# Row numbers by block, the first expert's weights split during the choice of tokens, a signal per gathered tile, and halved down units

## What was changed

Row numbers are worked out for one block of 512 slots at a time, two blocks ahead, in every block's step, where they were worked out for all four blocks of an expert in one step. The load of the first expert's weights, the split of them (ScalarE and GpSimd) and the list of slot numbers go into `choose_tokens`; the weights' buffers are therefore made outside both stages. Each gathered tile has a semaphore of its own, on which its transposes wait. Each unit's gate and up products signal by themselves, not once per pair. In `shared_expert` the second of two down units, where one unit follows in the next stage, is cut in two halves, the second half going to that next stage; the count is written as float16 and summed with a float16 matrix.

```diff
-        first.then_inc(self.pair_mm, 1)
-        second.then_inc(self.pair_mm, 1)
-
-    def down(self, pe, u, wd):
+            first.then_inc(self.pair_mm, 1)
+            second.then_inc(self.pair_mm, 1)
+
+    def down(self, pe, u, wd, tiles=range(TILES)):
...
-        for t in range(TILES):
+        for t in tiles:
...
-        last.then_inc(self.down_mm, 1)
+        if tiles[-1] == TILES - 1:
+            last.then_inc(self.down_mm, 1)
...
-        act.wait_ge(self.pair_mm, 2 * (u // 2 + 1))
+        act.wait_ge(self.pair_mm, 2 * u + 2)
...
-        dve.wait_ge(self.pair_mm, 2 * (u // 2 + 1))
+        dve.wait_ge(self.pair_mm, 2 * u + 2)
...
+    ALL, FIRST, SECOND = range(TILES), range(TILES // 2), range(TILES // 2, TILES)
+    shares = [[(u, ALL) for u in ready] for ready in downs]
+    for now, then in zip(shares, shares[1:]):
+        if len(now) == 2 and len(then) == 1:
+            held = now.pop()[0]
+            now.append((held, FIRST))
+            then.insert(0, (held, SECOND))
...
-        count = m.sb("count", [P, 2], F32)
+        count, same16 = m.sb("count", [P, 2], F16), m.sb("same16", [P, P], F16)
...
+            nc.vector.tensor_copy(same16[:], small[:, 0:P])
             nc.vector.tensor_copy(same[:], small[:, 0:P]).then_inc(same_done, 1)
...
-                        last = pe.matmul(small[:, 0:1], same[:], count[:, half:half + 1], start=half == 0, stop=half == 1)
+                        last = pe.matmul(small[:, 0:1], same16[:], count[:, half:half + 1], start=half == 0, stop=half == 1)
...
-                for u in downs[p]:
-                    ff.down(pe, u, w["sd"])
+                for u, tiles in shares[p]:
+                    ff.down(pe, u, w["sd"], tiles)
...
+def load_expert(nc, sp, weights, ring, wgu_dram, wd_dram, e, landed):
+
+    nat = weights["nat"][:, ring]
+    main = wgu_dram[e].rearrange("j d f -> d j f")
+    sp.dma_start(nat[:, :, 0], main[0:P]).then_inc(landed, 16)
+    sp.dma_start(nat[0:REST, :, 1], main[P:D]).then_inc(landed, 16)
+    sp.dma_start(nat[REST:P, :, 1], main[P:D]).then_inc(landed, 16)
+    sp.dma_start(weights["nat_d"][:, ring], wd_dram[e].rearrange("(f p) d -> p f d", p=P)).then_inc(landed, 16)
...
+        weights_in, weights_hi, weights_lo = m.sem("weights_in"), m.sem("weights_hi"), m.sem("weights_lo")
+        wgu, wd, nat, nat_d = (weights[x][:, 0] for x in ("wgu", "wd", "nat", "nat_d"))
...
+        @block.sync
+        def _(sp):
+            load_expert(nc, sp, weights, 0, wgu_dram, wd_dram, 0, weights_in)
...
+            nc.gpsimd.iota(weights["slots"][:], pattern=[[1, cap]], base=0, channel_multiplier=0,
+                           allow_small_or_imprecise_dtypes=True)
+            pool.wait_ge(weights_hi, 1)
+            for j in range(2):
+                nc.gpsimd.tensor_tensor(wgu[:, j, 2:4], nat[:, j], wgu[:, j, 0:2], ALU.subtract).then_inc(weights_lo, 1)
+            pool.wait_ge(weights_hi, 2)
+            nc.gpsimd.tensor_tensor(wd[:, :, 1], nat_d, wd[:, :, 0], ALU.subtract).then_inc(weights_lo, 1)
...
+            act.wait_ge(weights_in, 64)
+            nc.scalar.activation(wgu[:, :, 0:2], nat, ACT.Copy, scale=SPLIT)
+            nc.scalar.activation(nat, nat, ACT.Copy, scale=SPLIT).then_inc(weights_hi, 1)
+            nc.scalar.activation(wd[:, :, 0], nat_d, ACT.Copy, scale=SPLIT)
+            nc.scalar.activation(nat_d, nat_d, ACT.Copy, scale=SPLIT).then_inc(weights_hi, 1)
...
             def load(t):
-                if t.live(n) and t.slot(per) == 0:
+                if t.live(n) and t.c > 0 and t.slot(per) == 0:
                     ring = t.slot(PERIOD) // per
-                    need(sp, w_lo, t.use(per, PARTS, -PARTS))
...
+                    need(sp, w_lo, t.use(per, PARTS, -2 * PARTS))
+                    load_expert(nc, sp, weights, ring, wgu_dram, wd_dram, expert(t), nat_in[ring])
...
-                    sp.wait_ge(got[a], t.use(2, 16 * TILES, 16 * TILES))
-                    need(sp, ff.pair_mm, t.times(nf, -nf))
+                    need(sp, ff.pair_mm, t.times(2 * nf, -2 * nf))
                     for s in range(TILES):
+                        sp.wait_ge(got[a * TILES + s], t.use(2, 16, 16))
                         words = rows[:, a, s, 0:ROWS // 2].bitcast(F16)
...
-            nc.gpsimd.iota(slots[:], pattern=[[1, cap]], base=0, channel_multiplier=0,
-                           allow_small_or_imprecise_dtypes=True).then_inc(set_up, 1)
...
-                    a, q = t.slot(2), t.slot(per)
-                    if q == 0:
-                        need(pool, kept, t.use(per, SHARES, SHARES))
+                    a = t.slot(2)
+                    pool.wait_ge(ids_done, t.times(1, 1))
                     need(pool, chunks_in[a], t.use(2, TURNED))
                     need(pool, score_done, t.times(1, -1))
                     for s in range(TILES):
...
                             out=rows[:, a, s, :], out_offset=None, in_=pack_dram,
-                            in_offset=bass.IndirectOffsetOnAxis(ap=ids[:, t.slot(PERIOD) // per, z:z + 1], axis=0)
-                        ).then_inc(got[a], 16)
+                            in_offset=bass.IndirectOffsetOnAxis(ap=ids_of(t, s), axis=0)
+                        ).then_inc(got[a * TILES + s], 16)
...
-                if not t.live(n) or which >= len(pieces[t.slot(per)]):
+                if not t.live(n) or t.c < per or which >= len(pieces[t.slot(per)]):
...
-            def prepare_ids(i, part):
-
-                t = i.back(-LEAD)
-                if not t.live(n) or t.slot(per) != 0:
-                    return
-                if part == 0:
+            def limits_of(t):
+
+                if t.live(n) and t.slot(per) == 0:
+                    need(dve, rows_mm, t.times(1))
                     nc.vector.tensor_copy(limits[0:NT, 0:1], column(before, t)[0:NT])
                     nc.vector.tensor_copy(limits[0:NT, 1:2], column(upto, t)[0:NT]).then_inc(limits_done, 1)
                     dve.wait_ge(limits_done, t.use(per, 1, 1))
-                    need(dve, ids_mm, t.use(per, 1, 0))
                     mine = counts[0:NT, t.c // per, :]
                     nc.vector.tensor_scalar(reach[0:NT, :], mine, limits[0:NT, 0:1], None, ALU.add).then_inc(reach_done, 1)
-                elif part <= 4:
-                    cols = slice((part - 1) * 512, part * 512)
+
+            def own_slots(t):
+
+                if t.live(n):
+                    cols = slots_of(t)
+                    need(dve, ids_mm, t.times(1, 1 - per))
                     nc.vector.tensor_scalar(past[0:NT, cols], slots[0:NT, cols], limits[0:NT, 1:2], None,
                                             ALU.is_ge).then_inc(past_done, 1)
-                    dve.wait_ge(past_done, t.use(per, 4, part))
+                    dve.wait_ge(past_done, t.times(1, 1))
                     nc.vector.scalar_tensor_tensor(out=own[0:NT, cols], in0=slots[0:NT, cols], scalar=limits[0:NT, 0:1],
                                                    in1=past[0:NT, cols], op0=ALU.is_ge, op1=ALU.subtract).then_inc(own_done, 1)
 
-            def job(t, kind, what, share):
-                parity = t.slot(PERIOD) // per
-                if kind == "rows":
-                    dve.wait_ge(rows_mm, t.use(per, 4, what + 1))
-                    cols = slice(what * 512, (what + 1) * 512)
-                    nc.vector.tensor_tensor(earlier[:, cols], shared[:], slots[:, cols], ALU.is_le).then_inc(kept, 1)
-                if kind == "ids":
-                    dve.wait_ge(ids_mm, t.use(per, 1, 1))
-                    for s in range(2):
-                        need(dve, added[s], t.use(per, 16 * TILES * per // 2, -16 * TILES * per // 2))
-                    nc.vector.tensor_copy(ids[:, parity, :], shared[:, 0:ZT]).then_inc(kept, 1)
+            def earlier_rows(t):
+                if t.live(n):
+                    dve.wait_ge(rows_mm, t.times(1, 1))
+                    cols = slots_of(t)
+                    nc.vector.tensor_tensor(earlier[:, cols], shared[:], slots[:, cols], ALU.is_le).then_inc(earlier_done, 1)
+
+            def keep_ids(t):
+                if t.live(n):
+                    dve.wait_ge(ids_mm, t.times(1, 1))
+                    need(dve, added[t.slot(2)], t.use(2, 16 * TILES, -16 * TILES * (per - 1)))
+                    first = t.slot(per) * TILES
+                    nc.vector.tensor_copy(ids[:, t.slot(PERIOD) // per, first:first + TILES],
+                                          shared[:, 0:TILES]).then_inc(ids_done, 1)
 
             def keep_scores(t):
                 if t.live(n):
-                    need(dve, got[t.slot(2)], t.use(2, 16 * TILES, 16 * TILES))
+                    for s in range(TILES):
+                        dve.wait_ge(got[t.slot(2) * TILES + s], t.use(2, 16, 16))
                     words = rows[:, t.slot(2)].bitcast(F32)
                     at = ROWS // 2
                     mine = words[:, :, at + t.c // per]
...
             def step(i):
```

(105 more changed lines are left out.)

9 lines of the change are left out of this document (removed).

## The computation

```
x = hidden_states.reshape(n, d)                      # n = 16384, d = 192
scores = sigmoid(x @ gate_weight.T)                  # 16 experts
topk_score, topk_ids = top_k(scores.T, capacity)     # capacity = 2048
xg = x[topk_ids]
gate = silu(einsum('ecd,efd->ecf', xg, Wg))          # F = 768
up = einsum('ecd,efd->ecf', xg, Wu)
out = einsum('ecf,edf->ecd', gate * up, Wd) * topk_score[..., None]
y = zeros((n, d)).at[topk_ids.reshape(-1)].add(out.reshape(-1, d))
shared = silu(x @ Ws_g.T) * (x @ Ws_u.T) @ Ws_d.T    # F = 384
return y + shared
```

## Baseline

| what | us |
|---|---|
| median of three runs | 2670.69 (2666.26 to 2671.48) |
| profiled execution, its own time | 2674.5 |
| its span | 2672.8 |
| TensorE busy in the span | 2407.7 (90%) |
| VectorE busy | 1967.4 (74%) |
| ScalarE busy | 1450.4 (54%) |
| GpSimd busy | 1414.9 (53%) |
| TensorE busy from 1600 to 2600 us (`experts`) | 1000.00 of 1000 |
| TensorE busy from 1400 to 1438 us (`choose_tokens`, start of `experts`) | 5.54 of 38 |
| TensorE busy from 1438 to 1462 us | 10.38 of 24 |

### Profiler output for the unedited kernel

One profiled execution on the slowest core, in us unless ns is written; L12 is line 12 of the kernel. 1 busy time (PEld: TensorE's weight loads), 2 busy tenths in 40 slices (PEclk: granted clock), 3 DMA queues, 4 the chain that ended last, 5 costly groups with the idle time before them and its releaser, 6 DMA issues. The chain is left out here.

```text
span 2672.8 us, 69189 instructions
## 1 busy us (share of the span) xinstructions
PE 2407.7 (90%) x27416; PEld 1969.8 (74%) x27416; DVE 1967.4 (74%) x4255; ACT 1450.4 (54%) x1851; POOL 1414.9 (53%) x1604
## 2 busy tenths in 40 slices
PE   4999599999999858999963999999999999999997
PEld 4777266666666647888852888888888888888886
DVE  7999799999999835777754666666666666666653
ACT  5877589999999923333321444444444444444442
POOL 6886147676777770111112565655555565655553
PEclk9999699999999989999986999999999999999998
DMA  5776567766776436232314555545555555545542
GB/s 156 224 212 199 125 139 170 161 165 165 160 169 159 126 110 200 76 93 82 87 50 102 102 101 101 103 84 89 99 107 99 104 101 101 104 83 89 98 75 31
DMA packets 358882, 320.75 MB, mean 120 GB/s; under 512 B 159008, under 2 KB 331424, under 8 KB 358560
## 3 DMA queue, kind: packets, MB, share of 16 engines
q1 hardware_dynamic: 303264, 247.09, 36.4%
q0 software_dynamic: 55296, 69.25, 16.2%
HBM read 185.61 MB, written 105.38 MB: 109 GB/s over the span
## 5 line engine op out<-in xcount | busy, mean ns | idle before, releaser
L958 PE MATMUL experts_gu_ps<-experts_chunks,experts_wgu 128*128 128x256 f16 x6144 | 704.2, 273 | 20.2 <-DMA experts_chunks<-experts_rows 18.7
L958 PEld LDWEIGHTS experts_gu_ps<-experts_chunks,experts_wgu 128*128 128x128 f16 x6144 | 599.6, 98 | 90.4 <-issue 18.7
L1613 POOL DMA_INDIRECT out<-experts_y,experts_ids x256 | 414.6, 1620 | 439.1 <-DVE experts_y L1711 380.6
L996 ACT ACTIVATE experts_silu<-experts_gu_ps 128x512 f32<-128x512 f32 x384 | 208.4, 595 | 633.0 <-PE experts_gu_ps L963 629.6
L1010 DVE SCALAR_TENSOR_TENSOR experts_h<-experts_gu_ps,experts_silu 128x512 f32<-128x512 f32 x384 | 251.1, 686 | 385.7 <-PE experts_gu_ps L963 291.7
L979 PE MATMUL experts_y_ps<-experts_wd,experts_h_hi 128*128 128x192 f16 x3072 | 397.3, 246 | 0.8 <-DVE experts_h_lo L1017 0.8
L800 DVE TENSOR_SCALAR att_dist<-att_d_ps 128x512 f32<-128x512 f32 x576 | 377.1, 680 | 23.7 <-PE att_d_ps L695 11.7
L979 PE MATMUL experts_y_ps<-experts_wd,experts_h_lo 128*128 128x192 f16 x1536 | 377.8, 246 | 0.0
L1600 POOL DMA_INDIRECT experts_rows<-packs,experts_ids x256 | 270.1, 1055 | 128.9 <-issue 72.5
L1017 DVE TENSOR_TENSOR experts_h_lo<-experts_h,experts_h_hi 128x512 f16<-128x512 f32 x384 | 266.8, 695 | 38.6 <-ACT experts_h_hi L1003 0.5
L979 PEld LDWEIGHTS experts_y_ps<-experts_wd,experts_h_hi 128*128 128x128 f16 x3072 | 266.8, 98 | 35.4 <-issue 30.8
(11 more groups left out here) (212 smaller groups left out, 4518.7 us busy)
## 6 DMA issues: line engine op xcount, KB each, us to landing
att_moving<-stack SPq DMA_DIRECT2D x128, 192.0 KB
att_fixed<-stack SPq DMA_DIRECT2D x256, 96.0 KB
packs<-att_xpack SPq DMA_DIRECT2D x64, 224.0 KB, 3.1
gates_pack<-packs SPq DMA_DIRECT2D x32, 448.0 KB, 5.0
values<-emb_vals SPq DMA_DIRECT2D x64, 204.0 KB, 2.8
att_vals<-values SPq DMA_DIRECT2D x64, 204.0 KB
h<-emb_h SPq DMA_DIRECT2D x64, 192.0 KB
stack<-emb_q_parts SPq DMA_DIRECT2D x64, 192.0 KB
```

Of the source, the lines that this page charges most:

```text
L958: pe.matmul(self.gu_ps[v][:, half, j, :], w[v][j][:, s, cols], chunks[v][:, x, tokens], start=j == 0 and c == 0, stop=False, skip_group_ch ...
L996: self.nc.scalar.activation(self.silu[:, u % 2], self.gu_ps[u % 2][:, :, 0, :], ACT.Silu, scale=1.0 / SPLIT).then_inc(self.silu_done, 1)
L1613: nc.gpsimd.indirect_dma_start(out=out_dram, in_=y[:, a, s, :], in_offset=None, compute_op=ALU.add, out_offset=bass.IndirectOffsetOnAxis(a ...
```

## Expected

TensorE was taken to set the end, so time could come only from the experts' start and the shared expert: 20 + 6 + 8 = 34 us off, giving 2637 us, range 2624 to 2654, with chance 0.92 of faster.

## Measured

Faster: a run takes 1.4% less time than it did.

The changed kernel takes 2638.95 us (median of four runs, 2632.41 to 2640.59) against 2671.09 us for the kernel before, run beside it (2666.26 to 2675.38): 32.1 us less by the medians, a quotient of 0.9880. The ratio put on record for the two kernels is 0.9863 with a 95% interval of 0.9849 to 0.9876; it is not this quotient, and it would make the gain some 37 us. Either way the change is clear of the spread. The profiled execution took 2639.26 us, its span is 2637.6 us.

A forecast was written before the change was run, and what follows sets the result against it.

The forecast's parts named there:

- 20 at the experts' start: Experts' start: gather 17 us earlier plus transposes some 3 us sooner, together about 20 us off.
- the experts' row numbers stood behind the weights' split: Experts' start: VectorE's steps stood between split pieces awaiting weights; without that, gather near 1414.5 instead of 1431.91, 17 us earlier.
- A signal of its own for each gathered tile: Experts' start: transposes begin after one tile, some 3 us sooner, if the second expert's load does not hold them up.
- The step that failed outright: Choice of tokens, 1381 to 1409: long enough for the 10 us load and split on idle ScalarE and GpSimd, little to spare.
- The waits of TensorE for the hidden values: Shared expert: 7.6 us of waits in 16 stages; half a down unit moved and earlier signals should take about 6.
- The 30 counts: Shared expert: each count's four float32 passes take 0.53 us; two float16 passes save an estimated 0.28, 8 us over 30.
- The way to lose: Experts: row numbers in every block stop TensorE 0.62 us in each of 64 blocks, costing 40 us, 2677 us; slower 0.05.

## Review

### Why the sum came out right, and which of its terms did not

The change took 32.1 us off 2671.1 us because TensorE, which sets the end, stood less at the experts' start and stood and worked less in the shared expert. The shared expert got 19.1 us shorter: about 10 from its 30 counts, summed in float16 instead of float32, and about 9 from waits that went. The way from the end of the choice of tokens to the experts' first product got 19.1 us shorter too, nearly all of it because the first gather starts 5.0 us after the choice instead of 23.0. The choice itself got 3.6 us longer. The prediction was 34 us, as 20 at the experts' start, 6 for waits in the shared expert and 8 for the counts.

- That the experts' row numbers stood behind the weights' split was right, and so was the size: the gather was put 17 us earlier and came 18.0 us earlier. With the first expert's weights loaded and split in the experts' stage again, the gather starts 16.6 us after the choice's end instead of 5.0, the first product comes 9.0 us later, and the kernel takes 2643.57 us. The other 10.1 us of the 19.1 are there without the weights' move. By the timeline 6.4 of them are the earlier gather, with one block's numbers made instead of four blocks', and 3.7 the signal per tile; neither was tried alone.
- A signal of its own for each gathered tile was put at 3 us, if the second expert's load did not hold the tiles up. It gave 1.1 us, because the load did. The load starts just ahead of the gather, and the first transpose comes 5.65 us after the first gather. With that load moved into the choice it comes after 2.9 us, and the first product after 14.3 instead of 17.1 us. So the signal itself is worth some 3.9 us (18.2 before the change to 14.3), a little more than was put.
- The step that failed outright is the choice of tokens: it was taken to keep its length while the first expert's weights are loaded and split on idle engines. It went from 27.5 to 31.1 us. GpSimd's subtractions and VectorE's operations on two tiles of SBUF exclude each other: two VectorE operations of 1.22 and 1.23 us took 2.67 and 3.27 us, each ending 1.08 us after GpSimd's. With the subtractions out they took 1.23 us each, while the weights' load and ScalarE's passes stayed. How much is lost hangs on when GpSimd gets its weights: in the kernel with float32 counts they came later, and the choice took 32.4 us. An idle engine is not free if it holds what the busy one needs. The Trainium skill, SBUF — State Buffer, section "Who interferes with whom", says that a VectorE instruction with two SBUF inputs contends with a GpSimd instruction that reads SBUF; its section "Summary: rules for kernel authors" says that the second to issue is blocked until the first finishes. The trace agrees on both counts here: the four operations with one operand in PSUM took 2.48 us beside GpSimd as without it, and the other two stood until GpSimd's end.
- The waits of TensorE for the hidden values in the shared expert were put at 6 us, from 7.6 us in 16 waits. Of those, 1.6 us were one wait at the start, which stayed at 1.3; the other 15 went. They were under-sized. A wait that the timeline shows as 0.41 us cost its stage more: three stages shrank by 1.26 us, of which the two counts are 0.68, so the wait was worth 0.58 us and 15 of them about 9. The waits' rows count only the idle time of the matmuls; the weight loads stopped for 0.63 us at the same place (1350.18 us in the trace before). With whole down units put back, and the signals by unit kept, the waits return at some 0.2 us each, and the kernel takes 5.9 us longer. With halved units and one signal per pair the shared expert loses only 2.2 us, so the halved units carry most of it.
- The 30 counts were put at 8 us, 0.28 each. With float32 counts put back the kernel takes 9.3 us longer, and each count's stage 0.34 us, which is about 10 us in all.
- The way to lose was named: row numbers in every block could stop TensorE there, priced at 0.62 us a block and 40 us by an eighth of one measured wait, a share that no row gives. It did not happen, but by a hair, and for a reason that the prediction did not see. It counted the signals by unit only in the shared expert. With one signal per pair put back, the kernel takes 2651.97 us: the shared expert loses 2.2 us, while in the experts TensorE waits for VectorE's comparison of slots and the stage grows by 13.9 us, some 0.2 us a block. So the danger was real and a third of its price, and the earlier signals are what kept it away.

So three terms were a little small (waits, counts, gather), one was too large with the load in its way (the tiles' signal) and one was missing (the choice, 3.6 us against the change). That they nearly cancelled, and the sum of 34 us came so close, is in part luck.

### What to carry to other kernels

Before work is given to an engine that the profile shows idle, look at what the busy engine does in those microseconds: if GpSimd and VectorE both read from SBUF, the work can cost the path part of what it was to save, here 3.6 us out of 9.0. When work is put into every turn of a loop on the engine that sets the end, find the chain that must be ready when it gets there and how much it has to spare. Here it was next to nothing: signals that made the matmul 0.2 us late in each of 64 blocks cost 13 us.

### What the runs showed of the hardware

- GpSimd's fills held a VectorE operation too: a comparison of one float32 tile against a scalar, 1.28 us alone, took 4.98 us beside two fills of 2.65 and 1.05 us, and ended 1.08 us after them. Its own record begins at 1365.41 us, ahead of the first fill at 1365.66, with GpSimd's slot list under way until 1365.71; so to begin ahead of the fills was not enough. GpSimd could be the one that stood, too: its last subtraction in the changed kernel took 3.34 us for 1,152 columns, more than the 3.07 us of one of 1,536. By columns 2.30 us would be expected, an estimate; the VectorE operation that ended 1.1 us into it would make up the difference.
- The first transpose, which waits for the first gathered tile of 128 rows, began 4.5 us after the end of that tile's gather instruction while a load of 2.2 MB was under way (1400.58 to 1405.13), and 1.8 us after it without that load (1394.55 to 1396.33).
- The DMA transposes of the first blocks issue one after the other at 1.28 us each (ten in 12.81 us), so the eight of a block take some 10 us; this is the largest part of the 22.1 us that are still left between the choice and the first product.
